# Dense experts: gates multiplied in between the two matmuls, second weights stationary, sum over experts in PSUM

## The edit

The gates are split into three bf16 parts, set side by side as 96 columns, and turned to rows. For each item and half a matmul with a one-hot column of `sel_bf`, broadcast to 128 columns, spreads the item's gate row over all partitions (`spread_gates`). VectorE multiplies the gelu's output with that (`gated`), and the second weights become stationary: one f32 matmul of 512 columns adds to a PSUM bank that holds the sum over all items, opened by the bias matmul. At the end ScalarE copies the sum, TensorE turns it back and VectorE adds it to the residual. The weights lie elsewhere in SBUF, the first four items load during the attention, and the loops are written out.

```diff
+            def spread_gates(e):
+                for half in range(2):
+                    if e:
+                        pe.wait_ge(S["gated_done"], 2 * e - 1 + half)
+                    pe.matmul(ps[:, 4 + half, :], sel_bf[0:96, e:e + 1].to_broadcast([96, P]),
+                              gate_rows[:, half * HALF:(half + 1) * HALF], start=True, stop=True).then_inc(S["gb_ready"], 1)
+            def outputs(e):
+                for half in range(2):
+                    n = 2 * e + half
+                    pe.wait_ge(S["gated_done"], n + 1)
+                    pe.matmul(ps[:, 6 + half, :], w2s[:, e % 4, :], gated[n % 4], start=False, stop=(e == items0 - 1))\
+                      .then_inc(S["y_ready"], 1)
+            hidden(0)
             pe.wait_ge(S["gates_ready"], 1)
...
+            pe.wait_ge(S["gc_ready"], 1)
+            for t in range(TT):
+                last = pe.transpose(ps[0:96, 6 + t // 4, (t % 4) * P:(t % 4 + 1) * P], gate_cols[:, t, :], ident[:, :])
...
+            spread_gates(0)
+            for half in range(2):
+                pe.matmul(ps[:, 6 + half, :], b2_rows[:, :], gatesT[:, half * HALF:(half + 1) * HALF], start=True, stop=False)
+            for e in range(items0):
+                if e + 1 < items0:
+                    hidden(e + 1)
+                    spread_gates(e + 1)
+                outputs(e)
+            for half in range(2):
+                pe.wait_ge(S["yt_copied"], half + 1)
                 for t in range(4):
-                    last = pe.matmul(ps[:, 2 + half, t * P:(t + 1) * P], hid[half][:, t * P:(t + 1) * P], w2s[:, slot, :],
-                                     start=True, stop=True)
-                last.then_inc(S["y_ready"], 1)
...
+                    last = pe.transpose(ps[:, half, t * P:(t + 1) * P], turned[:, half * HALF + t * P:half * HALF + (t + 1) * P],
+                                        ident[:, :])
...
-            with act.Fori(0, items0 // 4) as i:
-                gelu_items(i)
+            for e in range(items0):
+                act.wait_ge(wit_loaded[e % 4], 48 * (e // 4 + 1))
+                gelus(e)
+            for half in range(2):
+                act.wait_ge(S["y_ready"], 2 * items0 - 1 + half)
+                act.copy(turned[:, half * HALF:(half + 1) * HALF], ps[:, 6 + half, :]).then_inc(S["yt_copied"], 1)
...
-                        for t in range(4):
-                            tt = 4 * half + t
-                            last = dve.scalar_tensor_tensor(out=res[:, tt, :], in0=ps[:, 2 + half, t * P:(t + 1) * P],
-                                                            scalar=gcol[:, k, tt:tt + 1], in1=res[:, tt, :],
-                                                            op0=ALU.mult, op1=ALU.add)
...
+            link(dve.tensor_copy(hi, gates[:, :, :]))
+            dve.tensor_copy(gate_cols[:, :, 0:32], hi)
+            link(dve.tensor_tensor(gate_rest, gates[:, :, :], hi, ALU.subtract))
+            link(dve.tensor_copy(mid, gate_rest))
+            dve.tensor_copy(gate_cols[:, :, 32:64], mid)
+            dve.tensor_tensor(gate_cols[:, :, 64:96], gate_rest, mid, ALU.subtract).then_inc(S["gc_ready"], 1)
+            dve.tensor_tensor(res[:, :, :], x_nat[:, :, :], xn[:, :, :], ALU.add).then_inc(S["base_ready"], 1)
+            for n in range(2 * items0):
+                dve.wait_ge(S["h_done"], n + 1)
+                dve.wait_ge(S["gb_ready"], n + 1)
+                if n >= 4:
+                    dve.wait_ge(S["y_ready"], n - 3)
+                dve.tensor_tensor(gated[n % 4], hid[n % 2], ps[:, 4 + n % 2, :], ALU.mult).then_inc(S["gated_done"], 1)
```

More of the change, by code:

```diff
@@ L147, in build_program @@
         sel = sb("sel", [P, STRIP])
+        sel_bf = sb("sel_bf", [P, STRIP], BF16)
         zeros = sb("zeros", [P, BANK], BF16)
@@ L178, in build_program @@
         gatesT = acc_sb[0:32, :]
-        gcol = sb("gcol", [P, 4, TT])
         b1s = sb("b1s", [P, 4])
@@ L188, in build_program @@
         after = kbuf[0].bitcast(F32)
-        w1s = after[:, 0:4 * P].rearrange("p (s n) -> p s n", s=4)
-        w2s = after[:, 4 * P:8 * P].rearrange("p (s n) -> p s n", s=4)
         hid = [probs[:, i, :] for i in range(2)]
+        gated = [probs[:, 8 + i, :] for i in range(4)]
+        osum_flat = osum[:, :, :, :].rearrange("p t h d -> p (t h d)")
+        gate_cols = osum_flat[:, 0:TT * 96].rearrange("p (t e) -> p t e", e=96)
+        gate_part = osum_flat[:, TT * 96:TT * 128].bitcast(BF16).rearrange("p (a t e) -> p a t e", a=2, e=32)
+        gate_rest = lg2[:, :, 0:32]
+        gate_rows = qbufs[0:96, 0:2, :].rearrange("p a n -> p (a n)")
         v_flat = v9[:, :, :, :].rearrange("p t h d -> p (t h d)")
@@ L198, in build_program @@
         xs_in = spare[:, 3 * inter1:3 * inter1 + RING * DIM].rearrange("p (s n) -> p s n", s=RING)
+        w1s = spare[:, 14 * P:18 * P].rearrange("p (s n) -> p s n", s=4)
+        w2s = spare[:, 18 * P:22 * P].rearrange("p (s n) -> p s n", s=4)
         wgu = v_flat[:, 0:RING * 2 * inter1].rearrange("p (s n) -> p s n", s=RING)
@@ L235, in build_program @@
         split_chain split_done weighed score_ready exp_done acc_copied den_ready
-        attn_ready rl_ready lg_ready e_ready gates_ready gt_ready gt_copied b2_ready h_ready h_done y_ready
-        y_read gcol_ready ew_ready ew_staged sim_ready sim_copied nmax_ready p_ready pt_ready pt_copied hq_ready
+        attn_ready rl_ready lg_ready e_ready gates_ready gt_ready gt_copied h_ready h_done y_ready gb_ready gated_done gc_ready gc_copied base_ready yt_copied yn_ready
+        ew_ready ew_staged sim_ready sim_copied nmax_ready p_ready pt_ready pt_copied hq_ready
         hq_read rc_ready mrow_ready gmax_ready bexp_ready bsum_ready batt_ready hc_ready wf_ready f_ready
@@ L240, in build_program @@
         rank_ready first_tokens experts_ready scattered y_stored gathered xt_ready xt_copied
-        t_gu_ready t_sg_done t_hd_ready ht_ready ht_copied down_done y_copied sh_loaded res1_ready xn_attn
+        t_gu_ready t_sg_done t_hd_ready ht_ready ht_copied down_done y_copied sh_loaded xn_attn
         out_stored cmax_ready rmax_stored co_chain gneg_ready top1_ready score1_ready pool_slot_free""".split()
@@ L344, in _, with load_item @@
                 load_keys(h, 0, KPAD, k_loaded[h])
+            def load_item(e):
+                slot = e % 4
+                if e >= 4:
+                    sp.wait_ge(S["y_ready"], 2 * (e - 3))
+                w1, w2, b1 = (we1[e], we2[e], be1[e]) if e < experts0 else (ws1, ws2, bs1)
+                for dst, src in [(w1s[:, slot, :], w1), (w2s[:, slot, :], w2), (b1s[:, slot:slot + 1], col(b1))]:
+                    sp.dma_start(dst, src).then_inc(wit_loaded[slot], 16)
             for n in range(PASSES - 1):
@@ L357, in _ @@
                     sp.dma_start(c_nat[0:KEY_TAIL, FULL, :], context_tail).then_inc(ctx_again, 16)
+                    for e in range(4):
+                        load_item(e)
             zero_rows = zeros[:, 0:2 * DIM].bitcast(F32).rearrange("p (a n) -> p a n", a=1)
@@ L362, in _ @@
               .then_inc(S["xs_zeroed"], 16)
[L365 to L383, removed]
+            for e in range(4, items0):
+                load_item(e)
+            sp.wait_ge(S["y_ready"], 2 * items0)
             for dst, src in [(sh_gu[:, 0:inter1], sh_gate), (sh_gu[:, inter1:2 * inter1], sh_up),
@@ L465, in _ @@
                 split_shift(n)
[L467 to L473, removed]
+            pool.wait_ge(S["attn_ready"], 1)
             pool.memset(ones[:, :], 1.0)
@@ L695, in _ @@
             sums(PASSES - 1)
-            pe.sem_inc(S["y_ready"], 8)
             pe.wait_ge(S["xn_attn"], 2)
@@ L716, in _, with hidden @@
             last.then_inc(S["rl_ready"], 1)
[L719 to L728, removed]
+            def hidden(e):
+                if e % 4 == e:
+                    pe.wait_ge(wit_loaded[e], 48)
+                else:
+                    pe.wait_ge(wit_loaded[e % 4], 48 * (e // 4 + 1))
+                for half in range(2):
+                    if e:
+                        pe.wait_ge(S["h_done"], 2 * e - 1 + half)
+                    pe.matmul(ps[:, half, :], w1s[:, e % 4, :], xnT[:, half * HALF:(half + 1) * HALF], start=True, stop=True)\
+                      .then_inc(S["h_ready"], 1)
@@ L729, in _ @@
+            hidden(0)
             pe.wait_ge(S["gates_ready"], 1)
             for t in range(TT):
-                last = pe.transpose(ps[0:32, 5 + t // 4, (t % 4) * P:(t % 4 + 1) * P], gates[:, t, :], ident[:, :])
+                last = pe.transpose(ps[0:32, 2 + t // 4, (t % 4) * P:(t % 4 + 1) * P], gates[:, t, :], ident[:, :])
+            last.then_inc(S["gt_ready"], 1)
+            pe.wait_ge(S["gc_ready"], 1)
+            for t in range(TT):
+                last = pe.transpose(ps[0:96, 6 + t // 4, (t % 4) * P:(t % 4 + 1) * P], gate_cols[:, t, :], ident[:, :])
@@ L748, in four_items @@
[L748 to L760, removed]
@@ L762, in _ @@
```

(57 more changed lines are left out.)

## The program it belongs to

```python
shared = gelu(x @ ws1 + bs1) @ ws2 + bs2
aff = softmax(x @ Wr + br)
vals, idx = top_k(aff, 3)
gates = sum(one_hot(idx, 31) * vals[..., None], axis=-2)
def step(acc, (W1, B1, W2, B2, g)):
    h = gelu(x @ W1 + B1)
    return acc + g[..., None] * (h @ W2 + B2)
routed = scan(step, 0, experts)          # 31 experts, DIM = INTER = 128
return shared + routed + x
```

## The kernel as it stood

| what | value |
|---|---|
| median of 3 runs | 1907.36 us (1905.61 to 1910.66) |
| profiled execution, its time | 1906.9 us |
| profiled execution, its span | 1905.3 us |
| TensorE, VectorE, ScalarE busy over the span | 91%, 68%, 60% |
| window 1430.00 to 1490.50 us: busy of TensorE, VectorE, ScalarE | 57.39, 37.63, 27.96 of 60.50 us |
| granted TensorE clock there, and in 1353.70 to 1372.00 us | 1.00 and 0.50 |
| `hidden`, line L721: 128 passes, two for each half | 592 ns median |
| `outputs`, line L744: 512 passes, eight for each half | 275 ns median |
| gelu, line L1054: 64 instructions | 687 ns median |
| weighted add, line L1297: 256 instructions | 343 ns median |
| chain of waits over the span: TensorE, SyncE queue, issue | 82%, 6%, 5% |

### Profiler output for the unedited kernel

How to read it: one execution, slowest core, us unless ns; L and a number is a source line. 1 busy time by engine, 2 the same in 40 slices (tenths; PEclk the granted TensorE clock), 3 DMA queues, 4 the chain that set the end, 5 groups by cost and what they waited for, 6 DMA issues and landing times.

```text
span 1905.3 us, 29628 instructions
## 1 busy us (share of the span) xinstructions
PE 1738.1 (91%) x9717; PEld 726.1 (38%) x9718; DVE 1304.9 (68%) x1782; ACT 1143.8 (60%) x2299; POOL 112.6 (6%) x324
## 2 busy tenths in 40 slices
PE   3579999999999999999999999998699899998495
PEld 1242222222222222222222322222566577777253
DVE  4458888888888887888888888871466555564453
ACT  2227777777777777777777777778244466563131
POOL 2110000000000000000000000000000000000232
PEclk8569999999999999999999999999699899998698
DMA  3003102102012021021020110003011000000275
GB/s 106 12 16 38 20 5 23 14 12 22 7 20 23 3 24 20 5 24 14 12 22 8 19 22 3 4 1 124 16 36 36 10 1 0 0 0 1 89 230 157
DMA packets 58662, 56.98 MB, mean 30 GB/s; under 512 B 15641, under 2 KB 54889, under 8 KB 56681
## 3 DMA queue, kind: packets, MB, share of 16 engines
q1 hardware_dynamic: 50355, 46.73, 12.8%
q0 software_dynamic: 2432, 6.30, 1.1%
q10 hardware_dynamic: 5760, 2.49, 0.5%
HBM read 31.61 MB, written 6.37 MB: 20 GB/s over the span
## 4 chain that ended last, share of the span: by engine, by line
PE 82%; SPq 6%; issue 5%; DVE 3%; ACT 3%; DMA 0%; POOL 0%; ACTq 0%; POOLq 0%; DVEq 0%
PE ps L654 21%; PE ps L647 20%; PE ps L581 17%; PE ps L782 4%; PE ps L801 4%; SPq L306 4%; PE ps L744 3%; PE ps L721 3%; PE ps L790 2%; ACT probs L1016 1%; PE ps L666 1%; SPq L301 1%; PE ps L894 1%; PE ps L533 1%; PE ps L593 1%
## 5 line engine op out<-in xcount | busy, mean ns | idle before, releaser
L1215 DVE TENSOR_REDUCE step_max<-ps 128x2 f32<-128x1024 f32 (+1 forms) x832 | 963.3, 1200 | 261.7 <-PE ps L581 261.7
L1016 ACT ACTIVATE probs<-ps 128x512 f32<-128x512 f32 x1632 | 843.5, 604 | 297.3 <-PE ps L647 297.2
L581 PE MATMUL ps<-kbufs,qbufs 75*128 75x512 bf16 (+1 forms) x1664 | 495.8, 381 | 53.2 <-DMA kbufs<-k_parts 53.2
L647 PE MATMUL ps<-qbufs,kbufs 78*128 78x512 bf16 x1632 | 501.2, 382 | 7.3 <-ACT probs L1016 5.5
L654 PE MATMUL ps<-probs,v 128*9 128x512 f32 x3264 | 435.1, 595 | 0.0
L647 PEld LDWEIGHTS ps<-qbufs,kbufs 78*128 78x128 bf16 x1632 | 123.8, 96 | 542.9 <-ACT probs L1016 414.4
L581 PEld LDWEIGHTS ps<-kbufs,qbufs 75*128 75x128 bf16 x1664 | 163.1, 99 | 212.3 <-DMA kbufs<-k_parts 46.9
L1343 DVE COPY probs<-ps 128x512 f32<-128x512 f32 (+1 forms) x104 | 69.7, 671 | 92.1 <-PE ps L790 92.1
L801 PE MATMUL ps<-kbufs,probs 128*128 128x128 f32 (+1 forms) x816 | 109.9, 278 | 0.1
L654 PEld LDWEIGHTS ps<-probs,v 128*9 128x9 f32 x3264 | 49.4, 88 | 154.4 <-ACT probs L1016 128.3
L1069 ACT COPY k_parts<-ps 128x512 f32<-128x512 f32 (+1 forms) x104 | 59.1, 569 | 81.6 <-PE ps L782 80.8
(11 more groups left out here) (216 smaller groups left out, 954.7 us busy)
## 6 DMA issues: line engine op xcount, KB each, us to landing
kbufs<-k_parts SPq DMA_DIRECT2D x135, 102.0 KB
kbufs<-in_ctx_dram SPq DMA_DIRECT2D x6, 1024.0 KB, 9.3
v<-L_ffn_routed_gate_w_dram SPq DMA_DIRECT2D x40, 128.0 KB, 2.9
v<-n_L_ffn_routed_up_w_dram SPq DMA_DIRECT2D x40, 128.0 KB, 3.7
v<-L_ffn_routed_down_w_dram POOLq DMA_DIRECT2D x40, 128.0 KB, 4.0
qbufs<-q_parts SPq DMA_DIRECT2D x288, 8.0 KB
kbufs<-in_L_ffn_We_dram SPq DMA_DIRECT2D x62, 64.0 KB, 1.9
xs_sorted<-zeros SPq DMA_DIRECT2D x1, 2560.0 KB, 16.9
```

What stands on the lines that cost most here:

```text
L581: last = pe.matmul(ps[:, 3 + t, 0:w], qbuf[n % 3][0:ROW_SHIFT, t * P:(t + 1) * P], kbuf[h % 3][0:ROW_SHIFT, s * BANK:s * BANK + w], start= ...
L647: pe.matmul(ps[:, place % RING_BANKS, :], kbuf[(n // 2) % 3][0:ROWS, t * P:(t + 1) * P], qbuf[n % 3][0:ROWS, :], start=True, stop=True).th ...
L1016: act.activation(probs[:, u % SLOTS, :], ps[:, place % RING_BANKS, :], ACT.Exp, scale=SCALE)\
L1215: dve.tensor_reduce(step_max[:, n % 2, 2 * pair:2 * pair + 2, s], ps[:, 3 + 2 * pair:5 + 2 * pair, 0:w], AX.X, ALU.max)\
```

## Forecast, written ahead of the run

TensorE was taken to bound the expert stage. The terms 14 - 5 - 1.5 + 0.5 + 1.5 summed to +9.5 us, with attention and second layer unchanged, giving 1916 us, between 1911 and 1921.

## Measured

Run time stayed within half a per cent, up by 0.42%.

| | before | after |
|---|---|---|
| median of 6 runs each, us | 1907.39 (1905.61 to 1910.66) | 1916.05 (1913.59 to 1917.14) |
| ratio after to before, with its 95% interval | | 1.0042 (1.0032 to 1.0053) |
| span of the profiled execution, us | 1905.3 | 1913.6 |
| from the last gate to the next layer norm, us | 129.25 | 136.51 |
| step from item to item away from a loop's turn, us | 3.51 | 3.87 |

The last three rows are from the traces. The kernel became 0.42% slower, +8.7 us by the medians. In the pair of profiles the expert stage accounts for +7.26 us; the stretch ahead of it is 1.81 us shorter and the one behind it 2.85 us longer.

What follows compares the result with a forecast made beforehand.

Steps and rivals of the forecast that it cites:

- spreading matmuls on TensorE: Expert stage: one added bf16 pass of 512 columns per half, about 0.22 us each, 64 of them add 14 us.
- table loads at the loop's turns no longer in the way: Old item loop: ScalarE's table load makes the half at each turn 0.71 us longer; unrolling drops seven, -5 us.
- fewer, longer passes in the output matmul, The third term: Output matmul: fewer weight loads may close small gaps, some 0.02 us a half, -1.5 us.
- ahead of the items: Before the first output: splitting the gates and its transposes replace two adds on VectorE, about even, +0.5 us.
- behind the last output, the tail: After the last output: a copy, four transposes and one add replace one group of adds, about +1.5 us.
- the short passes: Output matmul: one of 512 columns replaces four of 128; fewer weight loads may close small gaps, -1.5 us.
- VectorE and ScalarE have slack: Expert stage: taking the weighted add from VectorE and the gate copy from GpSimd gives nothing by itself.
- the strongest way to a smaller time: Output matmul of 512 columns at 0.72 us instead of 0.87: 64 halves give back 9 us, time about 1907 us.
- One step of the prediction: Old item loop: ScalarE loads its table anew at each turn; the unrolled code drops seven of these, -5 us.

## Afterwards

### Why the prediction was right, and where it was not

The main cause of the slowdown is the matmul that spreads a gate row over the partitions. TensorE was the engine that bounds the items, and the change gives it one more bf16 pass of 512 columns for every half. With all but the first item's spreading taken out of the changed kernel (every item then takes item 0's gates), the step from item to item fell from 3.868 to 3.433 us, 0.217 us for each matmul, and the kernel took 1899.01 us, faster than the kernel before at 1908.88 us on the same chip. So without that one matmul the change would have been a gain. Most of that gain isn't due to the new order of the products: the kernel before with only ScalarE's loop written out took 1899.83 us, with a step of 3.506 us.

The prediction said 1916 us, from 1911 to 1921; it was 1916.05 us. It added up what the change puts on and takes off TensorE in the expert stage, that is from the last gate to the next layer norm. Term by term, from the traces:

| term | forecast, us | measured, us |
|---|---|---|
| spreading matmuls on TensorE | +14 | +13.5 (62 x 0.217; two more lie in the front) |
| table loads at the loop's turns no longer in the way | -5 | -5.0 (six turns of 0.72 us, one of 0.65) |
| fewer, longer passes in the output matmul | -1.5 | -2.3 (64 x 0.036: 1.753 us a half before, 1.717 with the spreading left out) |
| ahead of the items | +0.5 | +0.43 |
| behind the last output | +1.5 | +0.90 |
| sum in the expert stage | +9.5 | +7.26 by the pair of traces |

The terms measured add up to 7.5 us; the remaining 0.3 us is probably the clock's rise, whose stretch is cut a little differently in the two kernels. The stage was thus forecast 2.2 us too high: 0.5 us by a spreading matmul that takes 0.217 instead of 0.22 us and is counted 64 times instead of 62, 0.8 us by the short passes, 0.6 us by the tail, and the rest by the clock.

The third term rests on one more run: with each hidden matmul of the changed kernel cut into four pieces of 128 columns the step grew from 3.868 to 3.936 us, 0.034 us for each matmul. The output matmul itself wasn't cut.

That the median met the forecast almost to the decimal is partly luck. +8.66 us has an interval of about 6 to 10 us, which holds the stage's 7.26 us. In the pair of profiles the part behind the experts was 2.85 us longer and the part ahead 1.81 us shorter. Neither is shown to come from the change: with the spreading left out, the same code behind the experts took 413.64 us, in the kernel before 414.95 us, and over seven profiles it lies between 413.6 and 417.8 us. What makes that stretch vary wasn't tried. The stage itself varies too: with ScalarE's gelus in a loop behind four items written out it took 133.30 us instead of 136.51 us at equal steps, because TensorE's clock rose earlier (last section). In the pair of profiles that gave +7.26 us the clock was 0.50 of full in both kernels until the items began.

That VectorE and ScalarE have slack, so that taking the weighted add off VectorE gains nothing, held: VectorE waits for TensorE in both kernels, 0.62 us in each half before and 2.58 us in each item after. What the prediction named as the strongest way to a smaller time, an output matmul of 512 columns at 0.72 us, did not come: four passes for two halves take 1.72 us, 0.86 us a half. That is about four times the 0.217 us of a bf16 pass. The Trainium skill, "FP8 and Floating Point Precision", section "TensorE Precision Notes", counts four passes through the array for true FP32, and the trace agrees in time, though it shows them as two records, 0.43 us from start to start.

One step of the prediction was right in size and incomplete in its reason: that the table loads cost 5 us and that writing the code out is what saves them. In the old order this holds. ScalarE idles for 1.06 us in each half there, but the load began only when the gelu would have begun, so it pushed the gelu back by its whole 1.28 us, and the outputs behind it began 0.62 us late (1432.23 instead of 1431.61 us). With only ScalarE's loop written out, and TensorE's loop kept, the kernel before lost its long halves, its stage became 5.57 us shorter and it took 1899.83 us instead of 1908.88 us. But in the new order writing out wasn't needed: with all gelus back in a loop and eight loads in the trace, the steps at the turns stayed at 3.87 us and the stage at 136.55 us. There TensorE does both hidden halves of the next item, the spreading and the outputs of this one before it needs a gelu again, ScalarE idles for 2.4 us in each item, and the load began 1.97 us ahead of its gelu. A load right in front of the gelu, as in the old order, wasn't run in the new one; by an estimate from the rows it would be hidden too.

So the change holds two things: a dear one, 13.5 us of work on the bounding engine, and a gain of 5 us that hides part of it and can be had in the kernel before by writing out one loop.

### What to carry to other kernels

Count what a rewrite adds in passes on the engine that bounds the stage; a cheap-looking broadcast matmul of 0.217 us, done 64 times, outweighs all that is saved on engines that wait. Look for a long step at regular places, such as a loop's turn, before redesigning: here an activation table loaded anew at each turn cost 5 us, and writing out one loop of the old kernel removed it. When a rewrite brings several effects, measure the pieces alone, since a gain unrelated to its idea can cover a good part of its cost.

### What was not expected of the hardware

- The granted clock rose at different times in kernels with the same work ahead of the items. From the last gate to the first hidden matmul in the loop its mean was 0.50 (1.2 GHz all along) in the kernel after, and 0.72, part of it at 2.4 GHz, with ScalarE's gelus in a loop behind four items written out. In both, TensorE had done the same transposes and waited 1.25 us for the gate rows. From the last gate to the hidden matmul of the third item it took 16.48 us in the one and 13.28 us in the other, a difference of 3.2 us with equal steps behind it. The Trainium skill, "TensorE: Matmul & The Clock Gate", Part 1, says that the number of slow first matmuls varies from run to run of the same kernel. That would fit, but no kernel was traced twice here, and the two differ in ScalarE's loop, so no run here shows it.
- A table load took 1283 ns in all 8 cases among the items of the kernel before, and the gelu behind it began at once (load at 1430.12 for 1.28 us, the next at 1431.41 us). The Trainium skill, "ScalarE: Activation LUTs", section "What ACT_TABLE_LOAD costs", has the 1283 ns too, and about 1380 ns more for a drain with each switch to a different set. The first of the 8 loads is such a switch, from the router's exponentials to gelu, and no such time is seen at it: a copy ended at 1364.07 us, the load began at 1364.09 and the gelu at 1365.38 us.
- Whether ScalarE's loop loads the table in each turn depended on what stood ahead of it: with four gelus written out ahead, the loop had no load at all; without them, it had one in each of eight turns.
